# The normalisation ahead of the router, moved from VectorE to GpSimd

## The edit

norm_x1 moves from VectorE's program to GpSimd's, with the same waits and the same operations. GpSimd's attention loop is written out instead of rolled: in iteration i it does norm_x1(i - 3) and then residual(i - 1). Pair 5 is normalised ahead of the last residual, pairs 6 and 7 after the iotas that make the numbers for the routing.

```diff
-            peeled(pool, residual, 0, 1, PAIRS - 1, PAIRS)
-
+            def norm_x1(j):
+                pool.wait_ge(rstd_ready, PAIRS + j + 1)
+                pool.sem_inc(waited[1], 1)
+                if not (isinstance(j, int) and j == 0):
+
+                    before_it = j - 1 if isinstance(j, int) and j == PAIRS - 1 else j
+                    pool.wait_ge(ncols_done, before_it)
+                    pool.sem_inc(waited[1], 1)
+                    pool.wait_ge(normed_stored, 16 * before_it)
+                    pool.sem_inc(waited[1], 1)
+                for q in range(2):
+                    ins = nc.gpsimd.tensor_scalar(normed_of(j)[:, q, :], row(2 * j + q, 0, D), moments[:, q, 0:1],
+                                                  moments[:, q, 1:2], ALU.subtract, ALU.mult)
+                ins.then_inc(normed_ready, 1)
+
+            def attention(i):
+                if has(i, 3, PAIRS):
+                    norm_x1(i - 3)
+                if has(i, 1, PAIRS):
+                    residual(i - 1)
+
+            for i in range(1, PAIRS):
+                attention(i)
+            norm_x1(PAIRS - 3)
+            residual(PAIRS - 1)
 
             pool.wait_ge(heads_done, B)
             nc.gpsimd.iota(expert_no, pattern=[[0, B], [1, E]], base=0, channel_multiplier=0,
...
             nc.gpsimd.iota(values[:, :, 0], pattern=[[P, B]], base=1, channel_multiplier=1,
                            allow_small_or_imprecise_dtypes=True).then_inc(numbers_ready, 1)
+            norm_x1(PAIRS - 2)
+            norm_x1(PAIRS - 1)
 
             pool.wait_ge(numbers_ready, 1)
...
@@ VectorE: the same function goes, with its four calls @@
-            def norm_x1(j):
-                dve.wait_ge(rstd_ready, PAIRS + j + 1)
...
-                for q in range(2):
-                    ins = nc.vector.tensor_scalar(normed_of(j)[:, q, :], row(2 * j + q, 0, D), moments[:, q, 0:1],
-                                                  moments[:, q, 1:2], ALU.subtract, ALU.mult)
-                ins.then_inc(normed_ready, 1)
-
...
                 if has(i, 1, PAIRS):
                     divide, sum_squares = after_heads(i - 1)
-                if has(i, 3, PAIRS):
-                    norm_x1(i - 3)
                 divide()
...
             divide, sum_squares = after_heads(PAIRS - 1)
             late_logits(PAIRS - 5)
-            norm_x1(PAIRS - 3)
             divide()
             sum_squares()
             late_logits(PAIRS - 4)
             stats_x1(PAIRS - 2)
             lo(E - 1, 0)
-            norm_x1(PAIRS - 2)
             late_logits(PAIRS - 3)
             stats_x1(PAIRS - 1)
-            norm_x1(PAIRS - 1)
             late_logits(PAIRS - 2)
             lo(E - 1, 1)
```

## The computation

```python
x = x + xattn(layernorm(x), ctx, ctx, ...)        # 16 sequences, 128 tokens, 256 columns
t = layernorm(x)                                  # (x - m) / sqrt(v + 1e-5), this is the normalisation
logits = t @ switch_w + switch_b                  # the router
routes, prob = argmax(softmax(logits)), max(softmax(logits))
for e in range(8):                                # experts: gelu(t @ w1 + b1) @ w2 + b2
    out = where(routes == e, expert_e(t), out)
x = x + out * prob
```

## Where the time went without the edit

| what | value |
|---|---|
| time, median of 3 runs | 344.44 us (344.38 to 346.78) |
| the profiled execution's own time | 346.03 us |
| span of the profile | 344.3 us |
| PE busy | 270.6 us (79%) |
| DVE busy | 255.9 us (74%) |
| ACT busy | 175.6 us (51%) |
| POOL busy | 113.4 us (33%) |

### Profiler output for the unedited kernel

One profiled execution on the slowest core, in us unless ns is written; L12 is line 12 of the kernel. 1 busy time (PEld: TensorE's weight loads), 2 busy tenths in 40 slices (PEclk: granted clock), 3 DMA queues, 4 the chain that ended last, 5 costly groups with the idle time before them and its releaser, 6 DMA issues.

```text
span 344.3 us, 8335 instructions
## 1 busy us (share of the span) xinstructions
PE 270.6 (79%) x2269; PEld 199.3 (58%) x2277; DVE 255.9 (74%) x621; ACT 175.6 (51%) x344; POOL 113.4 (33%) x91
## 2 busy tenths in 40 slices
PE   1888617999899879765540289999999999999990
PEld 1787502656446546545430187777777777777760
DVE  5754331389999999998789547877888888888771
ACT  2334521989779779734420045554554555555530
POOL 8400000004413404304603442453535363524243
PEclk9999955999969999997555579999999999999997
DMA  6888937699794886110080151232221313220200
GB/s 146 290 262 267 272 94 263 208 314 305 224 312 120 281 250 192 32 46 31 30 274 2 30 200 34 34 44 49 37 48 29 58 23 51 36 27 11 33 8 0
DMA packets 39538, 42.76 MB, mean 124 GB/s; under 512 B 7681, under 2 KB 34497, under 8 KB 39377
## 3 DMA queue, kind: packets, MB, share of 16 engines
q1 hardware_dynamic: 30432, 32.91, 31.7%
q0 software_dynamic: 4416, 5.12, 9.0%
q10 hardware_dynamic: 4656, 4.30, 3.6%
HBM read 31.63 MB, written 11.60 MB: 126 GB/s over the span
## 4 chain that ended last, share of the span: by engine, by line
PE 48%; DVE 21%; DMA 13%; issue 10%; SPq 3%; ACT 1%; DVEq 1%; POOLq 1%; POOL 0%; ACTq 0%
PE psum L935 18%; PE psum L954 17%; DMA rows<-in_x_dram 7%; PE psum L834 4%; DVE shared L1088 3%; DVE weights L1171 3%; DVE shared L1155 2%; PE psum L851 2%; DMA transposed_dram<-shared 2%; DMA shared<-decay_dram 2%; SPq L425 2%; PE psum L922 1%; DVE shared L1296 1%; DVE stat L1139 1%; PE psum L828 1%
## 5 line engine op out<-in xcount | busy, mean ns | idle before, releaser
L749 ACT ACTIVATE shared<-psum,b_cols,gelu_scale 128x128 f32<-128x128 f32 x184 | 69.3, 456 | 83.3 <-PE psum L935 83.3
L935 PE MATMUL psum<-shared,weights 128*128 128x128 f16 x1104 | 93.3, 222 | 1.2 <-DVE shared L1336 1.2
L935 PEld LDWEIGHTS psum<-shared,weights 128*128 x1104 | 78.5, 99 | 25.0 <-issue 3.3
L954 PE MATMUL psum<-weights,shared 128*128 x368 | 87.6, 327 | 1.0
L593 POOL DMA_INDIRECT out_dram<-shared,scatter_now x23 | 41.1, 1787 | 65.7 <-DVE shared L1366 65.7
L544 POOL TENSOR_TENSOR shared<-shared,head_rms 128x512 f32<-128x512 f32 x8 | 18.6, 2319 | 122.4 <-ACT head_rms L702 122.4
L834 PE MATMUL psum<-shared 128*128 128x512 f32 x64 | 35.3, 679 | 4.3 <-DVE shared L1088 4.3
L1171 DVE SCALAR_TENSOR_TENSOR weights<-weights,weight_scale 128x2048 f16<-128x2048 f32 (+1 forms) x16 | 38.0, 2374 | 0.5 <-issue 0.5
L851 PEld LDWEIGHTS psum<-shared 128*128 128x128 f32 x256 | 30.4, 193 | 11.1 <-issue 8.1
L851 PE MATMUL psum<-shared 128*128 128x96 f32 x256 | 31.8, 278 | 5.8 <-DVE shared L1116 3.0
L1346 DVE SCALAR_TENSOR_TENSOR shared<-shared,hidden_scale 128x512 f16<-128x512 f32 x46 | 34.6, 752 | 1.6
(11 more groups left out here) (175 smaller groups left out, 330.3 us busy)
## 6 DMA issues: line engine op xcount, KB each, us to landing
weights<-in_L_ffn_w_dram SPq DMA_DIRECT2D x16, 1024.0 KB, 6.1
transposed_dram<-shared ACTq DMA_DIRECT2D x16, 256.0 KB, 3.8
rows<-in_x_dram SPq DMA_DIRECT2D x16, 128.0 KB, 3.1
weights<-in_ctx_dram SPq DMA_DIRECT2D x16, 128.0 KB, 3.5
shared<-in_ctx_dram SPq DMA_DIRECT2D x16, 128.0 KB, 3.0
shared<-transposed_dram SPq DMA_DIRECT2D x64, 32.0 KB
shared<-transposed_dram SPq DMA_DIRECT2D x16, 128.0 KB
normed_dram<-shared SPq DMA_DIRECT2D x8, 256.0 KB, 2.3
```

Source lines behind the costliest of these rows:

```text
L749: ins = nc.scalar.activation(hidden[:, q, P * c:P * (c + 1)], hidden_ps[q][c // 4][:, P * (c % 4):P * (c % 4 + 1)], ACT.Gelu_apprx_tanh, b ...
L935: last = nc.tensor.matmul(hidden_ps[q][c // 4][:, P * (c % 4):P * (c % 4 + 1)], part(e, w_at + F * k + P * c, P), tok_cols[:, q, P * (KC * ...
L954: last = nc.tensor.matmul(out_, hid16[:, q, FC * P * j + P * c:FC * P * j + P * (c + 1)], w, start=(c == 0 and j == 0), stop=(c == FC - 1 ...
```

## Measured

Slower: a run takes 2.0% more time than it did.

The changed kernel takes 352.28 us (median of 4 runs, 351.08 to 353.85) against 345.15 us for the kernel before beside it: ratio 1.0203, 95% interval 1.0141 to 1.0264. It is slower, outside the predicted range of 341 to 348 us. The profiled run took 351.6 us with a span of 349.9 us.

What follows compares the result with a forecast made beforehand. The prediction took GpSimd's chain to bound the iteration, with VectorE waiting. Its terms summed as 344.4 - 1.5 - 1.2 + 2.3 = 344.0 us, between 341.0 and 348.0 in 8 of 10 cases.

Steps and rivals of the forecast that it cites:

- 1.3 us for the pair: Normalisation of a pair on GpSimd: estimated at 1.3 us, from GpSimd's 1.46 us for an add over 512 columns.
- The iterations: forecast -1.5 us: Steady attention iterations: statistics wait for GpSimd's normalisation yet start earlier, about 0.3 us an iteration, 1.5 in five.
- the 134.8 forecast: One iteration: L551 ends at 133.27, plus 0.2 hand-over and 1.3 for the pair; statistics start at 134.8, not 135.04.
- 1.68 us less work for VectorE: Steady iterations: VectorE loses two tensor_scalars per pair, 1.68 us times five, little of it on the path afterwards.
- Its case for slower: GpSimd's pair takes 2.5 us or more: 1 us on each of five iterations, 2 to 3 on tail; 350 us.
- Pair 5: forecast -1.2: Tail: pair 5's normalisation leaves a stretch where the residual add is already done, 1.2 us saved.
- Pairs 6 and 7: forecast +2.3: Tail: pair 6 queues behind GpSimd's last add and six iotas, pair 7 takes 1.3 instead of 0.74; 2.3 us lost.

## Looking back

### Why the prediction was wrong

**The main cause.** GpSimd takes 2.42 us to normalise a pair, where VectorE took 0.74 to 1.69, and the next steps stand in line behind it: in the iterations the next pair's statistics, which overwrite the moments it reads, and in the tail the transposes, logits and routing. With one add in its place (1.04 us, the arithmetic left out) and every wait kept, the kernel took 344.6 us (ratio to before 0.995) in place of 352.3 (1.020).

**The term that was mis-sized.** The prediction took 1.3 us for the pair, reasoning from GpSimd's residual add over the same 512 columns (1.46 us in the profile before). Measured, the two tensor_scalars over 256 columns take 1.22 us each. A tensor_scalar with one column of means and one of inverse roots is not priced like an add: one of them over 256 columns takes about as long as an add over 512, which was 1.04 us for rows added to themselves and 1.27 us for the residual add of the changed kernel.

**The price of an add.** The Trainium skill, "GPSIMD Engine Reference", section "Elementwise — side-by-side cycle accounting", gives about 2.6 cycles an element for a two-input tensor_tensor, and 768 ns at 1.2 GHz for 512 elements as the best case. By the first the add would take an estimated 1.1 us, and the trace agrees roughly (1.04 and 1.27). Whoever carried either figure over to this tensor_scalar pair would have made the prediction's mistake, since the trace shows 2.42.

**The iterations: forecast -1.5 us, measured +2.51.** The mechanism was the forecast one: the statistics wait for GpSimd, behind its residual add. The size was not. In the iteration from 129 us on, the pair ends at 135.68 instead of the 134.8 forecast, and VectorE had 4.4 us of holes ahead of its statistics in five iterations. With the iterations' five pairs back on VectorE alone, the six intervals from the first head scaling to the seventh took 78.32 us, against 78.19 before the change and 80.70 after. With the one add of 1.04 us they took 75.77. With a second buffer of moments, and the 2.4 us unchanged, they took 71.92 and the kernel 342.2 us: the time is lost in the wait, not by GpSimd's work being there. That run also had VectorE's and ScalarE's loops written out, so how much of its gain is theirs stays open.

**What VectorE gained.** The prediction counted 1.68 us less work for VectorE in each of five iterations, 8.4 us in all. VectorE was only 5.43 us less busy in the six intervals (69.24 instead of 74.67 us). Part of the 1.68 us was time beside GpSimd's add, and other instructions of VectorE now run beside it: one over 16 columns took 0.74 us there and 0.17 us later, when the add was over. What made up the rest of the 3 us was not separated.

**Smaller slips.** The prediction's own times, 134.8 instead of 135.04, give 1.2 us in five iterations and not 1.5. Its case for slower, 1 us more on each of five iterations and 2 to 3 on the tail, adds up to 351 or 352 us and not to 350.

**A part the prediction did not have: TensorE.** VectorE also waited 4.2 us for TensorE's values, between 88 and 160 us, a wait that the profile before does not have in that window. In the changed kernel the granted clock falls to half around 100, 128 and 142 us; in the kernel before it does so once in that time, around 98 to 104. TensorE's scores, first in the changed kernel and then in the kernel before:

```profile
126.80 3.10 PE L859 MATMUL psum<-shared 128*128 128x512 f32 x4 [2.34 <-DVE shared L1113]
```

```profile
126.49 1.98 PE L834 MATMUL psum<-shared 128*128 128x512 f32 x4 [1.66 <-DVE shared L1088]
```

The changed kernel, then the kernel before, in stretches of 2 us (the stretch and its length, the busy times of PE, PEld, DVE, ACT and POOL with their counts, the granted clock, 1.00 for 2.4 GHz and 0.50 for 1.2, then the DMA share and GB/s):

```profile
126.00:128.00 2.00, 1.20 (x3) 0.50 (x4) 1.97 (x5) 0.00 (x0) 0.00 (x0) 0.88 1.01 326
128.00:130.00 2.00, 2.00 (x5) 0.97 (x4) 2.00 (x2) 0.93 (x5) 0.67 (x1) 0.50 0.89 212
130.00:132.00 2.00, 2.00 (x17) 2.00 (x16) 2.00 (x3) 2.00 (x3) 1.83 (x1) 0.76 1.06 371
```

```profile
126.00:128.00 2.00, 1.51 (x4) 0.79 (x5) 1.97 (x4) 0.00 (x0) 0.00 (x0) 1.00 1.01 237
128.00:130.00 2.00, 2.00 (x18) 1.76 (x17) 2.00 (x2) 1.23 (x5) 0.98 (x1) 1.00 0.96 290
130.00:132.00 2.00, 1.85 (x17) 1.69 (x17) 2.00 (x4) 2.00 (x3) 1.72 (x2) 1.00 1.11 339
```

TensorE had stood idle 2.34 us ahead of its scores at 126.80 (1.66 in the kernel before), waiting for products that VectorE makes after the statistics. The four scores then took 3.10 us instead of 1.98 and the router's product 1.63 instead of 1.03, and VectorE's next divide came 1.75 us late. It is tempting to read all this as one chain that starts at GpSimd's 2.42 us, but the runs do not bear that out. With the one add of 1.04 us, where VectorE had only 0.2 us of holes ahead of its statistics, the clock still halved around 112 and 140 us, four scores took 3.59 us after TensorE had waited only 1.17 us, and VectorE waited 3.4 us for TensorE's values; and yet the six intervals took 75.77 us. With every normalisation on VectorE and only GpSimd's program written out, the clock halved twice too and the intervals took 78.59 us; with five pairs back on VectorE, and the tail on GpSimd, the clock stayed at 1.00 from 88 to 147 us and they took 78.32. So two halvings do not make the iterations long. Where the divide came 1.75 us late, the statistics could not have started before 135.68 anyway, when GpSimd's normalisation ended: they started at 135.99. No run held the clock fixed, so what it cost by itself is not shown.

**Pair 5: forecast -1.2, measured -0.82.** Right in sign and about in size, for the stretch from the seventh head scaling to the last.

**Pairs 6 and 7: forecast +2.3, measured +4.12.** The places were right: behind the last add and the iotas. The price was the same wrong one: 1.1 us too low for each of the two pairs, which with the forecast's 2.3 makes an estimated 4.5. With the iotas moved behind pair 6 the stretch from the last head scaling to the last logits shrank by 1.47 us, with a 1.04 us add for each pair by 2.12, and with pairs 5 to 7 back on VectorE by all of the 4.12; in that last run the stretch ahead of it, with pair 5, grew by 1.47. The first two were measured apart, and whether they add up was not tried.

**The other side was named.** The prediction's strongest way to slower was 2.5 us for the pair, with a time of 350 us. That is what happened, at 352.3. No row of the kernel before priced this tensor_scalar on GpSimd, and the sum was built on the cheap side. The sum of the terms, -0.4 us as forecast, is +5.81 us in the profiles.

**Not a cause.** Writing out GpSimd's program: the kernel before with that alone took 345.5 us (ratio 1.002, 1.0000 to 1.0041).

### What to carry to other kernels

Moving work from a full engine to an idle one pays only if nothing stands behind it: look for the buffer that ties the next step to it (here four numbers a partition) and double it first. Here the time went from 352.3 to 342.2 us with that, loops written out included. Price an operation on the new engine by a row of the same instruction form there, or by a run; here the price of another form over as many columns was off by almost a factor of two (1.3 us for 2.42). On an in-order engine ask also what lies ahead in its queue: the iotas alone, which nobody was waiting for, cost 1.47 us of the 4.12.

### What the runs showed of the hardware

- GpSimd's tensor_scalar with two column operands took 1.22 us over 256 columns in 16 instructions (1.21 to 1.37). Its tensor_tensor over 512 columns took 1.04 us for rows added to themselves (1.03 to 1.04) and 1.27 us for two different tiles, in the residual add of the changed kernel's iterations. Whether the column operands or the two arithmetic steps make the tensor_scalar dear was not tried.
- VectorE's low half of the weights and GpSimd's residual add hold each other up, and which of them pays goes by who started first. The add took 3.14 us when the low half was 0.31 us ahead of it, and ended 1.13 us after the low half. It took 1.26 us when it was itself 0.04 us ahead, with the low half at 3.37 us instead of 2.35. The Trainium skill, "SBUF — State Buffer", section "Who interferes with whom", says that a VectorE instruction with two SBUF inputs and a GpSimd instruction that reads SBUF share an interface, and that issue order decides who blocks; the trace agrees, with these numbers.
- A VectorE instruction with one tensor input was held up as well: a tensor_scalar over 16 columns in the changed kernel took 0.74 us at 91.45 us, beside the residual add, and ended 0.04 us after it. At 134.50, when the add was over, it took 0.17 us.
